# A four-layer gated cross-attention model on eight cores: attention of layers 2 to 4 with scores whose rows are the keys

## The chip, the cores and the metric

One Trainium2 chip, eight cores, one program on all of them. Each core takes two of the sixteen sequences with all the weights, and no core talks to another. The metric is the device time of the slowest core, in microseconds.

## The reference

Four layers, each a gated cross-attention and a gated mixture of eight experts. The four attentions and the four mixtures differ; layers are numbered 1 to 4 in this text and L = 0 to 3 in the code.

```python
# x: 16 x 100 x 256, ctx: 16 x 361 x 256; 16 heads
x = x + tanh(g_xattn[0]) * A0(layernorm(x), ctx, masks)   # heads of 64, masked
x = x + tanh(g_ffn[0])   * M0(layernorm(x))               # silu, top 2 of 8
x = x + tanh(g_xattn[1]) * A1(layernorm(x), ctx)          # heads of 16
x = x + tanh(g_ffn[1])   * M1(layernorm(x))               # relu, top 2
x = x + tanh(g_xattn[2]) * A2(layernorm(x), ctx)          # rope, rmsnorm of q and k
x = x + tanh(g_ffn[2])   * M2(layernorm(x))               # gelu, experts given
x = x + tanh(g_xattn[3]) * A3(layernorm(x), ctx)
x = x + tanh(g_ffn[3])   * M3(layernorm(x))               # gelu, top 1, 12 slots each

def A1(q, ctx):                                # A2, A3 alike, without the abs
    qh, kh, vh = proj(q, Wq, bq), proj(ctx, Wk, bk), proj(ctx, Wv, bv)
    scores = abs(einsum('bhsd,bhtd->bhst', qh, kh) / 4)
    attn = softmax(scores, axis=-1)
    return einsum('bhst,bhtd->bhsd', attn, vh) @ Wo.T + bo
```

## The kernel before

Each engine has a program of its own (`tensor_program`, `scalar_program`, `vector_program`, `pool_program` for GpSimd, `sync_program` for the loads), which runs in the written order and waits on counting semaphores. TensorE's results go to a ring of six PSUM banks (`RING`, tile `ring`); `unit_order` lists every unit of work that takes a bank, with the engine that empties it, and `free(name)` on TensorE waits until the unit six places earlier is emptied. Two more banks, tile `wide`, hold what is summed over many products. The stages follow each other: attention, mixture, attention and so on, with a few products for the next stage (`fillers`: its keys and values) at the seams.

Attention of layers 2 to 4 (L = 1, 2, 3). Every f32 query and key is split in bf16 parts (`PARTS` = 3) and eight of the nine products of parts (`Q_PART`, `K_PART`, `STACK` = 8) are stacked along the contraction: 8 x 16 = 128 rows in `qstack` and `kstack` (tiles `queries_or_hidden` and `keys`), so one bf16 product gives a head's scores, 100 queries by 361 keys, with f32 accuracy. The queries of the second sequence are split and stacked inside the head loop (`query_part`, `query_rest`, `query_low`, `stack_queries`). GpSimd splits the keys (`split_keys`) and, during the attention of layer 2, rotates and norms those of layer 3 (`rotate_keys`); the stack is then filled by DMA (`stack_keys`).

A core has 32 heads (two sequences of 16), and for each: `scores` (TensorE), `largest` (VectorE: the negated maximum of each query, tile `negmax`), `exponentials` (ScalarE: exp with the maximum as its bias, and the sum into `total`), `turn_probs` (TensorE: three f32 transposes of 100x121 pieces of `weights`), `keep_probsT` (VectorE or ScalarE: a copy to SBUF), and per pair of heads `mix` (TensorE: 12 products of `values` by the transposed probabilities, into `wide`). Scores run `AHEAD` = 3 heads ahead. In layer 2 ScalarE first writes absolute scores to `scores_kept` (`absolute`). After 16 heads the sums are inverted, spread (`spread_sums`) and transposed (`turn_sums`), VectorE multiplies (`attend`), and `project_group` projects with `Wo` padded to 512 rows, eight products. `keep_busy` adds products that nobody reads, so that TensorE's clock stays up: 20 before the stack of a phase, 16 behind the first scores, 2 a head. VectorE then adds the result to `x` and norms it (`add_attention`, `moments`, `norm`).

361 keys are taken as three pieces of 121 (`KP`, `STARTS`); keys covered twice have zeros in the values the second time (`no_values_twice`).

The last mixture uses six slots of expert weights; experts 4 and 5 are loaded into `keys`, `matrices` and `weights` once the attention of layer 4 no longer reads them, 6 and 7 once the first two experts are done.

Of the kernel before, what the change touches and what calls it, by code (L numbers as in the profile page):

```python
# [13 lines left out]
BF16 = mybir.dt.bfloat16  # L14
# [10 lines left out]
NT = NB * S  # L25
C = 361
CE = C + C % 2
KP = 121
STARTS = (0, 121, 240)
# [25 lines left out]
STACK = len(Q_PART)  # L55
SLOTS3_WIDTH = NB * E * GROUPS * GROUP
# [48 lines left out]
def turned_by(L, hh):  # L105

    every = (4, HEADS_ALL, 2, 2)[L]
    return "act" if hh % every == every - 1 and L != 1 else "dve"


def ahead_of(L):

    return PAIRS_AHEAD if L == 0 else AHEAD

# [9 lines left out]
AT_HIGH, AT_REST, AT_MIDDLE, AT_LOW, AT_QUERIES = 3, 4, 6, 7, 8  # L124
AT_SPREAD, AT_OUT, AT_ADD, AT_NORM, AT_XT = 16, 19, 23, 25, 27
AT_KEYS = 18
# [9 lines left out]
def unit_order():  # L136
# [4 lines left out]
    for L in range(LAYERS):  # L141
        score = [(f"s{L}.{hh}", "dve" if L == 0 else "act") for hh in range(HEADS_ALL)]
        U += score[:ahead_of(L)] + ([(f"v0.{t}.{n}", "dve") for t, n in LAST_VALUES] if L == 0 else [])
        for hh in range(HEADS_ALL):
            turned, ahead = [(f"t{L}.{hh}", turned_by(L, hh))], score[hh + AHEAD:hh + AHEAD + 1]
            if L == 0:
                ahead = score[hh + PAIRS_AHEAD - 1:hh + PAIRS_AHEAD + 1] if hh % 2 else []
            U += ahead + turned if L == 1 else turned + ahead
            U += {AT_QUERIES: stack_units(L, 1)[:1] if L else [], AT_QUERIES + 1: stack_units(L, 1)[1:] if L else [],
                  AT_SPREAD: sum_units(L, 0), AT_OUT: [] if L else [("out0.0", "dve")],  # L150
                  AT_XT: [(f"xT.f{L}.0", "act")]}.get(hh, [])
        fill, fill2 = fillers(L)
        U += sum_units(L, 1) + fill[:2] + ([] if L else [("out0.1", "dve")]) + fill[2:] + [(f"xT.f{L}.1", "act")]
# [39 lines left out]
def place(nc, stack):  # L193
# [46 lines left out]
    for n, name in enumerate(("wk", "wv")):  # L240
        M.w_high[name] = parts_over(f"{name}_high", 2048)[:, :].rearrange("p (k n) -> p k n", k=KD)
        if n == 0:
            M.q_low = heads_first(parts_over("queries_low_0", 8 * NT)[:, :])
        M.wset.append(sb(f"matrices{n}", [128, 6 * D + GROUPS * D]))
# [3 lines left out]
    M.kstack = keys[0:16 * STACK, 0:8 * NB * C].bitcast(BF16).rearrange("p (h t) -> p h t", h=HEADS)  # L248
# [17 lines left out]
    M.v = sb("values", [KP, NB * KT, D + 16])  # L266

    scores = sb("scores_kept", [128, 4 * C])
    M.masked = scores[0:S, :].rearrange("p (n t) -> p n t", n=4)
    M.kT = scores[:, :].rearrange("p (m t) -> p m t", m=KD)  # L270

    weights = sb("weights", [128, PARTS * KD * NB * C // 2])
    M.split_slot = M.wset[0][:, 0:KD * H_OF[3]], weights[:, 0:2 * H_OF[3]]
    M.probs = weights[0:S, 0:4 * C].rearrange("p (n t) -> p n t", n=4)
# [6 lines left out]
    M.qstack = shared[0:16 * STACK, 0:8 * NT].bitcast(BF16).rearrange("p (h t) -> p h t", h=HEADS)  # L281
# [8 lines left out]
    M.negmax = sb("negmax", [S, HEADS_ALL])  # L290
    M.total = sb("total", [S, HEADS_ALL])
# [37 lines left out]
    M.max_ready = steps("max_ready", [h for h in heads if h[0]])  # L329
    M.exp_ready = steps("exp_ready", [h for h in heads if h[0] < 2])  # L330
    M.values_mixed = steps("values_mixed", [(L, P) for L in range(LAYERS) for P in range(HEADS_ALL // 2)])
    M.sums_inverted = steps("sums_inverted", entries)
    M.sums_spread = steps("sums_spread", entries)
    M.attended_ready = steps("attended_ready", entries)
# [121 lines left out]
def sync_program(sp, M, A, out):  # L456
# [73 lines left out]
def tensor_program(pe, M):  # L530
# [58 lines left out]
    def matrices(L):  # L589
# [4 lines left out]
            [w[:, 6 * D:].rearrange("p (g n) -> p g n", g=GROUPS)]  # L594
# [25 lines left out]
    def stack_queries(L, b, half):  # L620
# [4 lines left out]
        out = bank(M, name)[0:16 * STACK, 0:8 * S // 2].bitcast(BF16)  # L625
# [16 lines left out]
    def scores(L, hh):  # L642
        name, (b, h) = f"s{L}.{hh}", divmod(hh, HEADS)
        l, r = M.qstack[:, h, b * S:(b + 1) * S], M.kstack[:, h, b * C:(b + 1) * C]
        fill(name, [(bank(M, name)[0:S, 0:C], l, r, True, True)])

# [14 lines left out]
    def turn_probs(L, hh):  # L661
        if L < 2:
            pe.wait_ge(M.exp_ready.sem, M.exp_ready.at((L, hh)))
        else:
            empty(f"s{L}.{hh}")
# [4 lines left out]
    def mix(L, P):  # L670

        v, w = (M.v0, 64) if L == 0 else (M.v, GROUP)
        for hh in (2 * P, 2 * P + 1):
            empty(f"t{L}.{hh}")
# [5 lines left out]
        for t in range(KT):  # L680
            for hh in (2 * P, 2 * P + 1):
# [3 lines left out]
                else:  # L685
                    out, c0 = M.wide[GROUP * (h % 4):GROUP * (h % 4 + 1), b, (h // 4) * S:(h // 4 + 1) * S], 16 * h
                op = pe.matmul(out, v[:, b * KT + t, c0:c0 + w], M.probsT[:, hh % 4, t * S:(t + 1) * S],  # L687
                               start=t == 0, stop=t == KT - 1)
        op.then_inc(M.values_mixed.sem, M.values_mixed.one((L, P)))

    def turn_sums(L, b):
        pe.wait_ge(M.sums_spread.sem, M.sums_spread.at((L, b)))
# [10 lines left out]
    def project_group(L, b, g):  # L703

        pe.wait_ge(M.attended_ready.sem, M.attended_ready.at((L, b)))
        op = pe.matmul(M.wide[0:S, b, 0:D], M.attendedT[:, g, :], matrices(L)[3][:, g, :], start=g == 0, stop=g == GROUPS - 1)  # L706
        if g == GROUPS - 1:
            op.then_inc(M.projected.sem, M.projected.one((L, b)))
# [5 lines left out]

    def attention(L):
        if L == 0:
            empty("q0.3")
# [1191 lines left out]
```

## Time and profile before

| | |
|---|---|
| plain runs | 581.37 and 595.11 us, median 588.24 |
| the profiled execution | 584.37 us |
| its span, slowest core (core 2) | 582.0 us |
| the other cores | 575.5 to 580.5 us |
| mean granted TensorE clock | 0.934 (core 2), 0.936 to 0.943 (others) |
| TensorE, VectorE, ScalarE, GpSimd busy | 89, 48, 38, 11% of the span |
| DMA | 75.7 MB, mean 130 GB/s |

Span is from the first to the last instruction of a core; the execution's own time is 2.4 us longer. The granted clock is a share of full speed, and 0.5 and 1.0 stand for the two levels, 1.2 and 2.4 GHz. In the views an engine's idle time is put down to what released it (`<-`). PE is TensorE, DVE VectorE, ACT ScalarE, POOL GpSimd, SPq the queue that issues loads. Starts in a timeline are from the span's start; two matmuls overlap, so the difference of two starts says more than a duration.

### The profile page before, as it was taken

The page shows a single profiled execution, that of the slowest core. Times are in us where ns is not written, and L with a number is a line of the kernel's source. Part 1 is how long each engine was busy: PE and PEld are TensorE (multiplying, and loading weights), DVE is VectorE, ACT ScalarE, POOL GpSimd, SP SyncE. Part 2 cuts the span into 40 slices and gives each one's busy share as a digit, 9 for nine tenths or more (in the row PEclk, how much of TensorE's full clock was granted, in tenths as well). Part 3 has the DMA queues.
Part 4 walks back from the last instruction along what each step waited for, and adds up shares of the span by engine and source line. Part 5 has one row for each costly group of instructions (what it writes and reads, how often), then busy time and mean ns, then how long its engine had stood idle before and what let it go on. Part 6 is the DMA issues. An engine that isn't in the chain of part 4 may idle for free.

```text
span 582.0 us, 9845 instructions; the slowest of 8 cores (575.5 to 582.0 us)
## 1 busy us (share of the span) xinstructions
PE 515.9 (89%) x3896; PEld 446.5 (77%) x3896; DVE 277.7 (48%) x650; ACT 222.2 (38%) x593; POOL 62.1 (11%) x49
## 2 busy tenths in 40 slices
PE   3899999799999979968999699859999999997794
PEld 3887777689999857757998577549999997775442
DVE  3767863543344587662114766343122116764521
ACT  4421754231222387722222477412121124864220
POOL 0400000500000392150000000050000000000000
PEclk9999999779999988995999799959999999999698
DMA  6621106814499900000589991000356999506080
GB/s 168 215 87 33 60 2 216 294 65 144 182 180 120 303 2 1 2 1 0 194 154 118 310 330 60 2 1 0 145 204 208 137 167 368 206 1 217 1 290 16
DMA packets 17717, 75.71 MB, mean 130 GB/s; under 512 B 3808, under 2 KB 11213, under 8 KB 12808
## 3 DMA queue, kind: packets, MB, share of 16 engines
q1 hardware_dynamic: 17672, 75.08, 47.3%
q8 instruction: 32, 0.52, 0.4%
q14 instruction: 13, 0.11, 0.1%
HBM read 66.00 MB, written 0.20 MB: 114 GB/s over the span
## 4 chain that ended last, share of the span: by engine, by line
PE 76%; DVE 11%; ACT 6%; DMA 3%; issue 3%; SPq 0%; DVEq 0%
PE ring L551 35%; PE wide L824 15%; PE ring L566 8%; PE wide L687 5%; PE wide L713 3%; PE wide L807 3%; DMA first_matrices<-in_experts 2%; PE wide L706 2%; PE ring L656 2%; ACT weights L1026 2%; DMA first_matrices<-in_wk 1%; PE ring L628 1%; DVE queries_or_hidden L1302 1%; ACT scores_kept L1011 1%; DVE negmax L1294 1%
## 5 line engine op out<-in xcount | busy, mean ns | idle before, releaser
L1562 DVE TENSOR_TENSOR queries_or_hidden<-query_parts_or_active,attended_or_weights 128x400 f32<-128x400 f32 x48 | 27.5, 575 | 102.4 <-ACT query_parts_or_active L1117 67.2
L566 PE MATMUL ring<-ident,weights 100*121 100x100 f32 x384 | 64.2, 283 | 6.3 <-ACT weights L1026 5.1
L551 PE MATMUL ring<-xnT,first_matrices 128*128 128x200 f32 x352 | 68.0, 356 | 1.9 <-ACT attended_or_weights L1089 1.2
L551 PEld LDWEIGHTS ring<-xnT,first_matrices 128*128 128x128 f32 x352 | 65.7, 206 | 3.1 <-ACT attended_or_weights L1089 2.3
L566 PEld LDWEIGHTS ring<-ident,weights 100*121 100x121 f32 x384 | 52.1, 188 | 13.6 <-ACT weights L1026 9.8
L551 PE MATMUL ring<-xnT,expert_slots 128*128 128x200 f32 x320 | 56.1, 332 | 0.0
L1294 DVE TENSOR_REDUCE negmax<-ring 100x1 f32<-100x361 f32 x96 | 48.8, 524 | 11.8 <-PE ring L551 11.4
L551 PEld LDWEIGHTS ring<-xnT,expert_slots 128*128 128x128 f32 x320 | 54.4, 190 | 0.0
L1302 DVE COPY queries_or_hidden<-ring 121x300 f32<-121x300 f32 x88 | 40.1, 463 | 21.4 <-PE ring L566 20.9
L1026 ACT ACTIVATE weights<-scores_kept,negmax 100x361 f32<-100x361 f32 x64 | 37.8, 591 | 29.1 <-DVE negmax L1291 29.1
L824 PE MATMUL wide<-queries_or_hidden,first_matrices 128*128 128x200 f32 x256 | 47.7, 344 | 0.0
L824 PEld LDWEIGHTS wide<-queries_or_hidden,first_matrices 128*128 128x128 f32 x256 | 45.7, 198 | 0.7 <-DVE queries_or_hidden L1562 0.5
L824 PE MATMUL wide<-queries_or_hidden,expert_slots 128*128 128x200 f32 x256 | 44.8, 332 | 0.0
L824 PEld LDWEIGHTS wide<-queries_or_hidden,expert_slots 128*128 128x128 f32 x256 | 43.5, 190 | 0.0
L1026 ACT ACTIVATE weights<-ring,negmax 100x361 f32<-100x361 f32 x64 | 35.9, 565 | 14.8 <-DVE negmax L1294 14.8
L1117 ACT ACTIVATE query_parts_or_active<-ring 128x400 f32<-128x400 f32 x32 | 16.1, 504 | 62.5 <-PE ring L551 62.5
L1711 POOL TENSOR_TENSOR x<-x,bo 100x512 f32<-100x512 f32 x5 | 6.4, 1279 | 304.6 <-DVE xn L1258 289.2
L687 PE MATMUL wide<-queries_or_hidden,values 121*32 121x100 f32 x576 | 34.8, 256 | 2.8 <-ACT queries_or_hidden L973 1.4
L713 PE MATMUL wide<-ident 128*128 128x112 bf16 x360 | 37.1, 223 | 0.0
L973 ACT ACTIVATE queries_or_hidden<-ring 121x300 f32<-121x300 f32 (+3 forms) x55 | 24.9, 458 | 26.3 <-PE ring L551 18.9
L713 PEld LDWEIGHTS wide<-ident 128*128 128x128 bf16 x360 | 26.0, 104 | 9.7 <-issue 7.0
L687 PEld LDWEIGHTS wide<-queries_or_hidden,values 121*32 121x32 f32 x576 | 24.1, 111 | 10.7 <-DVE queries_or_hidden L1302 5.7
(207 smaller groups left out, 787.2 us busy)
## 6 DMA issues: line engine op xcount, KB each, us to landing
first_matrices<-in_experts SPq DMA_DIRECT2D x8, 2048.0 KB, 19.7
expert_slots<-in_experts SPq DMA_DIRECT2D x6, 2048.0 KB, 21.1
keys<-weights SPq DMA_DIRECT2D x48, 180.5 KB, 16.4
first_matrices<-in_experts SPq DMA_DIRECT2D x4, 1536.0 KB, 7.8
expert_slots<-in_experts SPq DMA_DIRECT2D x4, 1536.0 KB, 12.8
first_matrices<-in_experts SPq DMA_DIRECT2D x4, 1024.0 KB, 15.0
expert_slots<-in_experts SPq DMA_DIRECT2D x4, 1024.0 KB, 13.7
matrices<-in_matrices SPq DMA_DIRECT2D x3, 1280.0 KB, 16.8
```

The costliest lines, as they stand in the source:

```text
L551: op = pe.matmul(o, l, r, start=first, stop=last)
L566: op = pe.transpose(o, i, ident[0:rows, 0:rows])
L687: op = pe.matmul(out, v[:, b * KT + t, c0:c0 + w], M.probsT[:, hh % 4, t * S:(t + 1) * S], start=t == 0, stop=t == KT - 1)
L713: pe.matmul(M.wide[:, 1, 4 * S:], M.ident16[:, :], M.ident16[:, 0:512 - 4 * S], start=True, stop=True)
L807: op = pe.matmul(M.wide[:, (n + 1) % 2, j * NT:(j + 1) * NT], ident[0:E, e:e + 1].broadcast_to([E, 128]), M.weightT[:, :], start=True, sto ...
L824: op = pe.matmul(M.wide[:, c, 0:NT], w[:, j, c * 128:(c + 1) * 128], M.hidden[:, e % 2, j, :], start=L == 2 and e == 0 and j == 0, stop=e ...
L973: act.activation(dst, src, fn, **kw).then_inc(done.sem, done.one(name))
L1026: op = act.activation(M.probs[:, hh % 4, :], source, ACT.Exp, bias=M.negmax[:, hh:hh + 1], scale=scale, accum_out=M.total[:, hh:hh + 1])
L1117: act.activation(a, bank(M, name)[:, 0:2 * NT], ACT.Gelu).then_inc(done.sem, done.one(name))
L1294: dve.tensor_reduce(M.negmax[:, hh:hh + 1], source, AX.X, ALU.max, negate=True, apply_absolute_value=L == 1)\
L1302: dve.tensor_copy(M.probsT[:, hh % 4, :], bank(M, name)[0:KP, 0:KT * S]).then_inc(done.sem, done.one(name))
L1562: dve.tensor_tensor(M.hidden[:, e % 2, 2 * u:2 * u + 2, :], a.rearrange("p (j t) -> p j t", j=2), M.weight_wide[:, e:e + 1, :].broadcast_t ...
```

## The change

Attention of layers 2 to 4 only; layer 1 keeps its way in functions of its own (`first_attention`).

- Each head's scores are computed twice. `scores` gives queries by keys as before, but only VectorE's maximum reads them, eight heads ahead (`LEAD`). `turned_scores` gives keys by queries: three products of `kstack` pieces (now 128 keys each, `KP`, `STARTS`) by `qstack`.
- The stack has six products of parts, 96 rows, and three more rows (`DEPTH` = 99): ones in `kstack`, set once by GpSimd, and in `qstack` the negated maximum in three bf16 parts. So the keys-first scores come out with the maximum subtracted.
- Per four heads (`MAXIMA`) VectorE splits four maxima with four small dependent steps (`split_maxima`), TensorE transposes the parts (`stack_maxima`), and ScalarE copies them to `qstack` (`keep_maxima`).
- `exponentials` goes from the bank to SBUF (`turned`, six buffers), in the shape that `mix` reads: no transposes, no copies, no sums.
- In layer 2 the maximum can't be subtracted ahead of the absolute value. There ScalarE takes the absolute value, TensorE spreads the maxima over 128 partitions (`spread_maxima`), and VectorE adds them (`shift`, two SBUF operands) before the exponential.
- `values` has 32 columns a head, 16 of values and ones behind them (zeros for keys counted twice), so `mix` gives the sums as a row. ScalarE copies the mixed result (`keep_mixed`), TensorE turns it (`turn_mixed`), VectorE divides (`divide`), TensorE turns it back (`turn_sums`), ScalarE copies, and `project` takes two products.
- `keep_busy` per head: 2, 1, 1 in layers 2, 3, 4. In layer 4 two loads of experts wait for other events.

```diff
-KP = 121
-STARTS = (0, 121, 240)
+KP = 128
+STARTS = (0, 128, 233)
-AHEAD = 3
-BUSY_PHASE, BUSY_FIRST, BUSY_HEAD = 20, 16, 2
+BUSY_PHASE, BUSY_FIRST = 20, 16
+BUSY_HEAD = (0, 2, 1, 1)
-Q_PART = (0, 0, 0, 1, 1, 1, 2, 2)
-K_PART = (0, 1, 2, 0, 1, 2, 0, 1)
+Q_PART = (0, 0, 0, 1, 1, 2)
+K_PART = (0, 1, 2, 0, 1, 0)
+MAX_ROW = 16 * STACK
+DEPTH = MAX_ROW + PARTS
+MAXIMA = 4
+LEAD = 8
+TURNS = 6
...
-    M.v = sb("values", [KP, NB * KT, D + 16])
+    M.v = sb("values", [KP, NB * KT, HEADS * GROUP])
...
-    sp.wait_ge(M.filled.sem, M.filled.at(f"s3.{HEADS_ALL - 1}"))
+    sp.wait_ge(M.filled.sem, M.filled.at(f"t3.{HEADS_ALL - 1}"))
     load_expert(3, SLOTS)
-    sp.wait_ge(M.filled.sem, M.filled.at(f"t3.{HEADS_ALL - 1}"))
+    sp.wait_ge(M.values_mixed.sem, M.values_mixed.at((3, HEADS_ALL // 2 - 1)))
...
+    def turned_scores(L, hh):
+        name, (b, h) = f"t{L}.{hh}", divmod(hh, HEADS)
+        rows = slice(0, MAX_ROW if L == 1 else DEPTH)
+        if hh % MAXIMA == 0:
+            empty(f"mx{L}.{hh // MAXIMA}")
+        fill(name, [(bank(M, name)[0:KP, t * S:(t + 1) * S], M.kstack[rows, h, b * C + STARTS[t]:b * C + STARTS[t] + KP],
+                     M.qstack[rows, h, b * S:(b + 1) * S], True, True) for t in range(KT)])
+
+    def stack_maxima(L, j):
+        pe.wait_ge(M.max_split.sem, M.max_split.at((L, j)))
+        name = f"mx{L}.{j}"
+        free(name)
+        out = bank(M, name)[MAX_ROW:DEPTH, 0:MAXIMA * S // 2].bitcast(BF16)
+        for n in range(MAXIMA):
+            op = pe.transpose(out[:, n * S:(n + 1) * S], M.max_parts[:, MAXIMA * j + n, 0:PARTS], M.ident16[0:S, 0:S])
+        op.then_inc(M.filled.sem, M.filled.one(name))
...
+    def attention(L):                                   # TensorE
+        keep_busy(BUSY_PHASE)
...
+        for hh in range(MAXIMA + 2):
+            scores(L, hh)
+        stack_maxima(L, 0)
+        if L == 1:
+            spread_maxima(0)
+        for hh in range(MAXIMA + 2, LEAD):
+            scores(L, hh)
+        keep_busy(BUSY_FIRST)
+        for hh in range(HEADS_ALL):
+            turned_scores(L, hh)
+            if hh + LEAD < HEADS_ALL:
...
+                scores(L, hh + LEAD)
+            j = maxima_at(hh)
+            if j:
+                stack_maxima(L, j)
+                if L == 1:
+                    spread_maxima(j)
+            if hh % 2 and hh > 1:
+                mix(L, hh // 2 - 1)
+            keep_busy(BUSY_HEAD[L])
...
+        mix(L, HEADS_ALL // 2 - 1)
+        turn_mixed(L, 1)
...
+        turn_sums(L, 1)
+        project(L, 1)
...
     def exponentials(L, hh):                            # ScalarE
+        name, probs = f"t{L}.{hh}", M.turned[:, hh % TURNS, :]
+        if L == 1:
+            act.wait_ge(M.scores_shifted.sem, M.scores_shifted.at((1, hh)))
+            act.activation(probs, M.shifted_scores[:, hh % 4, :, :].rearrange("p t q -> p (t q)"), ACT.Exp)\
+                .then_inc(M.exp_ready.sem, M.exp_ready.one((1, hh)))
+        else:
+            keep(name, probs, bank(M, name)[0:KP, 0:KT * S], ACT.Exp)
...
     def largest(L, hh):                                 # VectorE
...
+        if hh % MAXIMA == MAXIMA - 1:
+            dve.wait_ge(done.sem, done.at(name))
+            split_maxima(L, hh // MAXIMA)
+
+    def split_maxima(L, j):
+        own = slice(MAXIMA * j, MAXIMA * (j + 1))
+        parts = M.max_parts[:, own, :]
+        then(dve.tensor_copy(parts[:, :, 0], M.negmax[:, own]))
+        then(dve.tensor_tensor(M.max_rest[:, own], M.negmax[:, own], parts[:, :, 0], ALU.subtract))
+        then(dve.tensor_copy(parts[:, :, 1], M.max_rest[:, own]))
+        dve.tensor_tensor(parts[:, :, 2], M.max_rest[:, own], parts[:, :, 1], ALU.subtract)\
+            .then_inc(M.max_split.sem, M.max_split.one((L, j)))
+
+    def shift(hh):
+        j = hh // MAXIMA
+        if hh % MAXIMA == 0:
+            dve.wait_ge(M.emptied["act"].sem, M.emptied["act"].at(f"mb1.{j}"))
+        dve.wait_ge(M.emptied["act"].sem, M.emptied["act"].at(f"t1.{hh}"))
+        own, minus = M.shifted_scores[:, hh % 4, :, :], M.minus_max[:, j % 2, hh % MAXIMA, :]
+        dve.tensor_tensor(own, own, minus.unsqueeze(1).broadcast_to([KP, KT, S]), ALU.add)\
+            .then_inc(M.scores_shifted.sem, M.scores_shifted.one((1, hh)))
...
-    dve.memset(M.v[:, :, D:], 0.0)
+    dve.memset(M.v[:, :, :], 1.0)
...
     def split_keys(L):                                  # GpSimd
+        if L == 1:
+            pool.wait_ge(M.filled.sem, M.filled.at(f"s0.{HEADS_ALL - 1}"))
+            pool.memset(M.kones, ONES).then_inc(M.ones_set, 1)
+            pool.wait_ge(M.ones_set, 1)
```

## Rows read from the trace of the kernel before

**Rows 1.** The page, busy time, share and instructions of each engine

```profile
PE 515.9 (89%) x3896; PEld 446.5 (77%) x3896; DVE 277.7 (48%) x650; ACT 222.2 (38%) x593; POOL 62.1 (11%) x49
```

**Rows 2.** Timeline of TensorE, layers 2, 3, 4: start, us, engine, line, work, count

```profile
200.79 0.62 PE L551 MATMUL ring<-keys,queries_or_hidden 128*100 128x361 bf16 x3
...
246.50 0.71 PE L687 MATMUL wide<-queries_or_hidden,values 121*32 121x100 f32 x12
...
328.61 1.11 PE L551 MATMUL ring<-keys,queries_or_hidden 128*100 128x361 bf16 x3
...
367.94 0.71 PE L687 MATMUL wide<-queries_or_hidden,values 121*32 121x100 f32 x12
...
491.99 0.63 PE L551 MATMUL ring<-keys,queries_or_hidden 128*100 128x361 bf16 x3
...
529.99 0.71 PE L687 MATMUL wide<-queries_or_hidden,values 121*32 121x100 f32 x12
531.40 1.97 PE L706 MATMUL wide<-matrices,attended_or_weights 128*100 128x256 f32 x8 [0.69 <-DVE attended_or_weights L1331]
```

**Rows 3.** Timeline of TensorE, a quiet pair of heads in layer 3

```profile
340.94 0.52 PE L628 MATMUL ring<-ident,query_parts_or_active 100*128 100x100 bf16 x8
...
344.22 0.71 PE L687 MATMUL wide<-queries_or_hidden,values 121*32 121x100 f32 x12
344.87 0.27 PE L713 MATMUL wide<-ident 128*128 128x112 bf16 x2
344.97 0.52 PE L566 MATMUL ring<-ident,weights 100*121 100x100 f32 x3
345.33 0.32 PE L551 MATMUL ring<-keys,queries_or_hidden 128*100 128x361 bf16 x1
...
346.19 0.71 PE L687 MATMUL wide<-queries_or_hidden,values 121*32 121x100 f32 x12
```

**Rows 4.** Groups by line: line, operation, count, busy us, mean ns, idle before, releaser

```profile
L1562 DVE TENSOR_TENSOR queries_or_hidden<-query_parts_or_active,attended_or_weights 128x400 f32<-128x400 f32 x48 | 27.5, 575 | 102.4 <-ACT query_parts_or_active L1117 67.2
...
L1026 ACT ACTIVATE weights<-ring,negmax 100x361 f32<-100x361 f32 x64 | 35.9, 565 | 14.8 <-DVE negmax L1294 14.8
...
L1153 ACT ACTIVATE query_parts_or_active<-attended_or_weights 100x768 bf16<-100x768 f32 x12 | 10.1, 842 | 9.7 <-DVEq L1397 4.6 <-DVE attended_or_weights L1436 3.8 <-DVE attended_or_weights L1428 1.3
...
L1268 DVE MEMSET wide_values<- 2x1024 f32 x2 | 1.8, 912 | 0.5 <-DVE wide_values L1318 0.5
...
L1490 DVE TENSOR_TENSOR route_equal<-route_equal,reverse 100x16 f32<-100x16 f32 x5 | 0.9, 174 | 0.2
```

**Rows 5.** VectorE's reductions: ns least, median, most, and when

```profile
L1294 DVE TENSOR_REDUCE negmax<-ring x96: 469/523/534, 201.1 to 526.7; 100x1 f32<-100x361 f32 x96
```

**Rows 6.** Timeline of ScalarE in layer 3: a copy and the next operation

```profile
340.16 0.43 ACT L973 ACTIVATE queries_or_hidden<-ring 121x300 f32<-121x300 f32 x1
340.46 0.58 ACT L1026 ACTIVATE weights<-ring,negmax 100x361 f32<-100x361 f32 x1
```

**Rows 7.** Timelines of VectorE and GpSimd in layer 2, then VectorE in layer 3

```profile
201.14 1.85 DVE L1294 TENSOR_REDUCE negmax<-ring 100x1 f32<-100x361 f32 x4 [0.56 <-PE ring L551]
...
208.70 1.59 DVE L1436 TENSOR_TENSOR attended_or_weights<-attended_or_weights,query_parts_or_active 100x256 f32<-100x256 f32 x1
...
206.57 3.44 POOL L1740 TENSOR_TENSOR wide_values<-wide_values 121x1536 f32<-121x1536 f32 x1
...
337.05 0.41 DVE L1436 TENSOR_TENSOR attended_or_weights<-attended_or_weights,query_parts_or_active 100x256 f32<-100x256 f32 x1
```

**Rows 8.** Stretches of layer 2: busy of PE, PEld, DVE, ACT, POOL; PEclk, DMA, GB/s

```profile
198.00:216.00 18.00, 13.83 (x175) 11.04 (x173) 14.15 (x25) 12.50 (x35) 16.61 (x10) 0.97 0.23 96
216.00:222.00 6.00, 6.00 (x52) 5.19 (x51) 3.53 (x8) 4.21 (x12) 1.16 (x3) 0.53 0.01 3
222.00:228.00 6.00, 5.88 (x68) 4.75 (x68) 4.93 (x12) 5.29 (x17) 0.00 (x0) 1.00 0.00 0
```

**Rows 9.** Timeline of TensorE, last mixture: a wait for a load

```profile
569.36 1.58 PE L551 MATMUL ring<-first_matrices,queries_or_hidden 128*32 128x256 f32 x16 [1.89 <-DMA first_matrices<-in_experts]
```

More of the change, by code:

```diff
@@ L273, in place @@
     M.split_slot = M.wset[0][:, 0:KD * H_OF[3]], weights[:, 0:2 * H_OF[3]]
+    M.turned = weights[:, 0:TURNS * KT * S].rearrange("p (n t) -> p n t", n=TURNS)
     M.probs = weights[0:S, 0:4 * C].rearrange("p (n t) -> p n t", n=4)
@@ L701, in project_out, with project @@
         fill(name, [(bank(M, name)[0:S, 0:D], M.attendedT[:, m, :], M.w0["wo"][:, m, :], m == 0, m == 7) for m in range(8)])
[L703 to L708, printed above, removed]
+    def project(L, b):
+        empty(sum_units(L, b)[0][0])
+        wo = matrices(L)[3]
+        for k in range(KD):
+            op = pe.matmul(M.wide[0:S, b, 0:D], M.attendedT[:, GROUPS + k, :], wo[:, k, :], start=k == 0, stop=k == KD - 1)
+        op.then_inc(M.projected.sem, M.projected.one((L, b)))
     def keep_busy(products):
@@ L765, in attention @@
             filler(name)
-        if L == 0:
-            project_out(1)
-        else:
-            for g in range(GROUPS):
-                project_group(L, 1, g)
+        turn_sums(L, 1)
+        project(L, 1)
         for name in fill_now[2:]:
@@ L957, in tensor_program @@
     for L in range(LAYERS):
-        attention(L)
+        if L:
+            attention(L)
+        else:
+            first_attention()
         if L < 3:
@@ L1042, in roots, with first_attention @@
         inverse_root(M.rstd[:, own], M.mv[:, own, 1], M.eps[0:S, 0:1], name, M.roots_ready.sem, M.roots_ready.one(name))
+    def first_attention():
+        behind = 3
+        for hh in range(HEADS_ALL):
+            if hh >= behind:
+                keep_probsT(hh - behind)
+            masked_exponentials(hh)
+            if hh == AT_SPREAD:
+                spread_sums(0)
+            if hh == AT_SPREAD + behind:
+                keep_sums(0, 0)
+            if hh == AT_ADD + 2:
+                roots("f0", (0,))
+            if hh == AT_XT + behind:
+                keep_xT("f0", 0)
+        for hh in range(HEADS_ALL - behind, HEADS_ALL - 1):
+            keep_probsT(hh)
+        spread_sums(1)
+        keep_probsT(HEADS_ALL - 1)
+        keep_sums(0, 1)
+        for name, _ in fillers(0)[0]:
+            keep_filler(name)
+        roots("f0", (1,))
+        keep_xT("f0", 1)
     def attention(L):
-        behind = AHEAD - 1 if L == 1 else AHEAD
+        keep_maxima(L, 0)
+        query_part(L, 1, 0)
         if L == 1:
@@ L1220, in scalar_program @@
     for L in range(LAYERS):
-        attention(L)
+        if L:
+            attention(L)
+        else:
+            first_attention()
         if L < 3:
@@ L1313, in first_values, with divide @@
+    def divide(L, b):
+        name, own = f"am{L}.{b}", slice(b * HEADS, (b + 1) * HEADS)
+        filled(name)
+        mixed = bank(M, name)[0:S, :].rearrange("p (h w) -> p h w", w=GROUP)
+        then(dve.reciprocal(M.total[:, own], mixed[:, :, 16]))
+        dve.tensor_tensor(M.sums[:, 0:D].rearrange("p (h d) -> p h d", d=16), mixed[:, :, 0:16],
+                          M.total[:, own].unsqueeze(2).broadcast_to([S, HEADS, 16]), ALU.mult).then_inc(done.sem, done.one(name))
     def first_values(which):
@@ L1368, in attention @@
+    def attention(L):
+        for hh in range(MAXIMA):
+            largest(L, hh)
+        if L == 2:
+            weigh_queries(1)
+            norm_queries(1)
+        for hh in range(MAXIMA, LEAD):
+            largest(L, hh)
+        for hh in range(HEADS_ALL):
+            if L == 1:
+                shift(hh)
+            if hh + LEAD < HEADS_ALL:
+                largest(L, hh + LEAD)
+            if hh == THEN_REST:
                 query_rest(L, 1)
-            if L and hh == AT_LOW:
+            if hh == THEN_LOW:
@@ L1689, in vector_program @@
     for L in range(LAYERS):
-        attention(L)
+        if L:
+            attention(L)
+        else:
+            first_attention()
         if L < 3:
```

398 lines of the change are left out of this document (220 added, 178 removed).

## The prediction

> **What bounds the kernel now.** I read the page first: TensorE is busy 89% of the span [rows 1]. The chain that ended last is 76% TensorE, so a change is worth what it takes from TensorE's time, stage by stage. The timeline of TensorE gives the stages. From the first score to the last product with the values the attention of layer 2 takes 246.50 - 200.79 = 45.7 us, that of layer 3 367.94 - 328.61 = 39.3 and that of layer 4 529.99 - 491.99 = 38.0 [rows 2]: 123 us of 582, and only they change. Then the timeline of a quiet pair of heads in layer 3: 1.97 us from one product with the values to the next, without a gap [rows 3]. There TensorE is the bound; the stages run at 39.3 / 16 = 2.5 us a pair, so the rest is waiting and side work. The groups and timelines of VectorE and ScalarE [rows 4 to 6] say how near they are; those of VectorE and GpSimd in layer 2 show a stall of another kind [rows 7, 8].
>
> **TensorE, per head (layers 3, 4).** In [rows 3] issue times count: 12 products with the values 0.65 a pair, 2 filling products 0.10, three f32 transposes 0.36, one score 0.16. The transposes go. In their place come three bf16 products of 99x128 by 99x100; the nearest row is 8 bf16 transposes from 340.94 to 341.30, 45 ns each [rows 3], so 0.14. One filling product fewer is -0.05. The maxima add four 3-column bf16 transposes per four heads, at 45 ns again 0.05 a head. Sum: 0.98 - 0.36 + 0.14 - 0.05 + 0.05 = 0.76 us a head, 3.05 per four heads. Layer 2 keeps two filling products and spreads the maxima with one 400-column product: about 0.86.
>
> **VectorE.** Now it reduces every score (523 ns [rows 5]; 0.46 back to back, four in 1.85 [rows 7]) and copies transposed probabilities. The copies go. Four dependent steps on 100x4 are added per four heads, each behind its predecessor: a 100x16 step takes 174 ns and some 30 ns of handover [rows 4], so 4 x 0.21 = 0.85, and the first also waits for the end of the reduction. Per four heads 3 x 0.46 + 0.56 + 0.85 = 2.8 us; TensorE needs 3.05. They are near equal and wait for each other: TensorE issues the score eight heads ahead, then stops at the maxima (`stack_maxima`) until VectorE has reduced the score six ahead and split it; queued behind that stop are the products with the values, the next keys-first scores and the next scores, for which VectorE waits. Following the four-head loop: after a split VectorE has two scores (0.95), TensorE meanwhile does 0.2 + 0.65 + 0.35 before the next, then two more scores and the split: 3.2 us, at most 3.5. I take 3.3.
> In layer 2 a shift is added: 300 elements from two SBUF operands. 400 elements take 575 ns [rows 4] and 256 take 0.41 [rows 7], so 0.46, some 0.39 back to back. A head costs 0.46 + 0.39 + 0.22 = 1.07 there, above TensorE's 0.86: VectorE becomes the bound. 32 heads are 34.2; query parts, stack copy, division, residual, moments and norm add 3.4, about 37.6 us.
>
> **ScalarE.** The exponential falls from 361 elements with a sum (565 ns and the sum's reading [rows 4]) to 300 without; a 300-element copy takes 0.43 and lets the next start after 0.30 [rows 6]. Its transposed copies go, the maxima add 0.12 a head. Under 0.5 in layers 3 and 4 and about 0.9 in layer 2 (absolute values 0.32, exponential 0.32, maxima and their spread 0.25): never the bound.
>
> **Layers 3 and 4.** Opening: four reductions 2.4, split 0.85, transposes, copy by ScalarE and 16 filling products: first keys-first scores 4.6 us after the first score in layer 4, 5.5 in layer 3, where the clock is at half. Then 24 heads with a score ahead, 6 x 3.3 = 19.8; 8 without at 0.55 to 0.6, 4.2 to the start of the last product; side work that is not covered (query stacks 0.7, mixed result turned, turned back and projected 1.0, VectorE's share of the division, residual and norm about 1) 2.8. Layer 3: 32.3 against 39.3, -7.0. Layer 4: 31.4 against 38.0, -6.6. The end is now a chain over three engines: ScalarE copies 400 columns (0.5), TensorE turns four (0.4), VectorE inverts and divides (0.7), TensorE turns two (0.2), ScalarE copies (0.35), TensorE projects with two products instead of eight (0.5), with handovers 3.1 against 533.37 - 530.64 = 2.7 now [rows 2]; fillers cover the division in layer 3. +0.4 each. The smaller middle and low query copies (842 ns of ScalarE for three copies [rows 4], two now) save at most 0.5 where TensorE waits for them, counted as nothing. Less filling and a wait before the first maxima may cost clock: after gaps in layer 2 TensorE's granted clock was 0.53 from 216 to 222 us [rows 8]. From nothing to 3 us a layer; I take 0.5, since the 16 filling products stay and the loop keeps TensorE over 85% busy. Layer 3: -6.1, layer 4: -5.7.
>
> **Layer 2: the GpSimd stall.** GpSimd rotates the keys of layer 3 here: it is busy 16.6 us from 198 to 216 [rows 8]. VectorE's 100x256 subtraction of two SBUF operands, 0.41 us in layer 3, took 1.59 beside it and ended when GpSimd's 3.44 us operation from 206.57 did [rows 7]; the reductions out of PSUM never took more than 534 ns [rows 5]. So VectorE operations with two SBUF operands get through about once per GpSimd operation. Before, this stage had two such operations; after, every shift is one, and the two subtractions of every split.
> The Trainium skill says this of the hardware (SBUF — State Buffer, "SBUF: two separate sides"): VectorE and GpSimd share a port pair under an exclusive lock held for a whole instruction, and a VectorE operation with two SBUF inputs, or one in a two-port mode, needs it; the loser blocks fully. The row of 1.59 us agrees.
> Walking GpSimd's operations (0.98 to 3.44 us) from the first split at 203: with two locked steps a split, the first split ends near 205.7, the second near 213, and by 218.3 VectorE has 10 maxima, 2 splits and 3 shifts, 7.9 us of its 37.6. If the two conversions lock as well, the first ends near 210 and 5.4 us are done at 218.5. So 29.7 to 32.2 us are left: 248.0 to 250.7. The second GpSimd burst (12 products for the unit keys) adds 1.5, the last exponential 0.5, start and clock 1 to 2: last product near 252 (range 246 to 257) against 246.5: +5.5, with the tail +5.9. What bounds it from below is VectorE's own 37.6 without any stall: 239.3, a gain of 7.
> The same page gives single-source f32 copies within SBUF as two-port work, so by it the conversions lock and the layer costs 2.5 more than with free conversions, within my range.
>
> **Other edits.** Setting `values` to ones: 3072 elements; 1024 take 0.91 us [rows 4], so 2.6 where next to nothing stood, on VectorE ahead of the first values; five of six banks of cover remain, some 0.3 is left. Two additions of 256 per unit of values for one of 512: 0.1 each, behind TensorE's fillers. The memset of ones on GpSimd (5776 elements, at most 13 us at the rate of 1536 in 3.44 [rows 7]) is queued ahead of `split_keys(1)`, whose stacks are read a whole mixture later; nobody waits. 128 instead of 121 key rows: nothing, the free sizes stay. 12 instead of 16 stack transfers a layer: TensorE did not wait for them. Expert 4 of layer 4 is issued after the last keys-first scores instead of the last score, some 5 us later against the end of attention, but used 25 us after it; the DMA wait before expert 6 [rows 9] hangs on the first expert's end, and shifts along.
>
> **Sum.** The profiled execution took 584.4 us (span 582.0); the two plain runs 581.4 and 595.1, median 588.2, of which the upper is the odd one. 584.4 + 5.9 - 6.1 - 5.7 + 0.3 = 578.8; I say **579**, -0.9%.
>
> **Rivals.**
> First, **the loops close well and the stall is short**: the four-head loop at 3.05, TensorE's own work, gives another -1.5 each in layers 3 and 4, no clock loss -1, and layer 2 stays even because shifts queue little. 584.4 - 8.6 - 8.2 + 0.3 = 568. For it: in the quiet pair only issue bounds TensorE, so its queue can run dense [rows 3]; against: the stall in [rows 7]. Chance 0.28.
> Second, **the new waits give all back**: every four heads a round trip VectorE, TensorE, ScalarE, TensorE (split, transposes, copy, scores) is paid in full, 4.2 us instead of 3.3: +5.4 in each of layers 3 and 4, 590. The lead of eight heads speaks against, ring of six banks for it. Chance 0.12.
> Third, **slower: the clock falls in layer 2 and stays low through much of the attention**. TensorE is now idle through most of 203 to 218, and behind it is only 0.86 / 1.07 = 80% busy. At half clock a head costs it 1.7 us, more than VectorE's 1.07: 32 heads 54 us and opening, +12, and with openings of layers 3 and 4 at half, +3 each over my figure, 597. It decides if the clock does not come back within some ten heads. Against: at half clock TensorE is fully busy, and the stretch after 222 is at 1.00 again [rows 8]. Chance 0.10.
> The forecast (572 to 587) has 0.50.
>
> **How the numbers follow.** About 2% is what a measurement of this kernel can tell from no change: 572.7 and 596.1. Faster: the first rival and the low edge of the forecast, 0.32. Slower: most of the third rival, 0.10. Within: 0.58. Range 567 to 592: from the first rival to the second, leaving out the third and the extremes.
>
> **What would show it.** Right: no f32 transposes of `weights` in layers 2 to 4; three keys-first products per head at about 0.14; in layer 2, shifts of 1 to 3 us beside GpSimd and 0.47 after, VectorE busiest, TensorE waiting for VectorE at the maxima, last product near 252 counted from an unchanged start; in layers 3 and 4, 32 us from first score to last product. Wrong: shifts of 0.47 beside GpSimd, granted clock of 0.5 past the openings, TensorE waiting for ScalarE in the loops, or the stack transfers ending last.

## The result and the profile after

The changed kernel takes 598.64 us (median of 11 runs, 596.98 to 614.28), the kernel before 590.9 (10 runs, 581.18 to 608.15). The ratio is 1.0267, 95% interval 1.0238 to 1.0296: slower by 2.7%, where 579 was forecast and 592 was the upper end of the range. The profiled execution took 598.89 us, span 597.1 on core 1. In some executions the cores of a die have a lower clock already ahead of the changed stages; where an experiment's profile had such dies, only its cores whose layer 2 starts before 203.5 us are compared, by medians of their stages and spans (594.7 us for the changed kernel).

The page, as in [rows 1]:

```profile
PE 514.6 (86%) x3924; PEld 438.8 (73%) x3924; DVE 286.0 (48%) x723; ACT 204.4 (34%) x497; POOL 67.5 (11%) x50
```

TensorE is as busy as before (514.6 against 515.9 us) in a span 15 us longer: the loss is waiting and slow clock, not work. Its timeline on core 1 gives the stages as [rows 2] did before, first score and last product with the values of layers 2, 3 and 4, then the projection of layer 4:

```profile
199.77 1.09 PE L577 MATMUL ring<-keys,queries_or_hidden 96*100 96x361 bf16 x6
...
271.14 1.22 PE L740 MATMUL wide<-weights,values 128*32 128x100 f32 x12
...
354.12 2.02 PE L577 MATMUL ring<-keys,queries_or_hidden 96*100 96x361 bf16 x6
...
388.55 0.71 PE L740 MATMUL wide<-weights,values 128*32 128x100 f32 x12
...
514.24 1.09 PE L577 MATMUL ring<-keys,queries_or_hidden 96*100 96x361 bf16 x6
...
546.81 0.71 PE L740 MATMUL wide<-weights,values 128*32 128x100 f32 x12
...
550.44 1.34 PE L771 MATMUL wide<-matrices,attended_or_weights 128*100 128x256 f32 x4 [0.49 <-ACT attended_or_weights L1057]
```

Layer 2 takes 71.4 us (45.7 before), layer 3 34.4 (39.3), layer 4 32.6 (38.0). The medians of the eight cores are 68.7, 34.0 and 32.6 against 45.6, 39.3 and 38.0. So layers 3 and 4 gave 5.3 and 5.4 us, and layer 2 took 23.1. Its stretches on core 1 (busy time of PE, PEld, DVE, ACT, POOL, then the granted clock):

```profile
198.00:204.00 6.00, 2.86 (x47) 2.40 (x44) 4.38 (x7) 0.83 (x1) 5.95 (x5) 0.92 0.00 0
204.00:222.00 18.00, 11.21 (x86) 7.59 (x86) 14.14 (x27) 7.88 (x18) 11.75 (x8) 0.50 0.00 1
...
234.00:246.00 12.00, 10.01 (x86) 6.59 (x84) 7.37 (x22) 6.87 (x19) 1.32 (x4) 0.50 0.00 0
```

From 204 us on no engine fills a stretch, and the clock is at its lower level, 1.2 GHz, where [rows 8] was back at 1.00 after 222 us. Two things are seen here. First the opening, VectorE's splits of the first two groups of maxima and a shift, and one of the GpSimd operations beside them:

```profile
202.02 1.53 DVE L1445 CAST max_parts<-negmax 100x4 bf16<-100x4 f32 x1
203.59 0.91 DVE L1446 TENSOR_TENSOR max_rest<-negmax,max_parts 100x4 f32<-100x4 f32 x1
204.52 0.93 DVE L1447 CAST max_parts<-max_rest 100x4 bf16<-100x4 f32 x1
205.48 0.17 DVE L1448 TENSOR_TENSOR max_parts<-max_rest,max_parts 100x4 bf16<-100x4 f32 x1
...
209.02 0.16 DVE L1446 TENSOR_TENSOR max_rest<-negmax,max_parts 100x4 f32<-100x4 f32 x1
209.21 2.61 DVE L1447 CAST max_parts<-max_rest 100x4 bf16<-100x4 f32 x1
...
211.94 2.07 DVE L1458 TENSOR_TENSOR scores_kept<-scores_kept,queries_or_hidden 128x300 f32<-128x300 f32 x1
...
209.02 2.78 POOL L1936 TENSOR_TENSOR wide_values<-wide_values 128x1536 f32<-128x1536 f32 x1
```

TensorE at the same time, the transposes of these maxima and what they waited for:

```profile
205.71 0.49 PE L689 MATMUL ring<-ident,max_parts 100*3 100x100 bf16 x4 [4.85 <-DVE max_parts L1448]
```

The same steps take 0.17 (conversion and subtraction) and 0.46 us (shift) once GpSimd is still; TensorE stands idle for 4.85 us, and from 204 us on its clock is at 0.50. Second, the loop behind it. One group of four heads on core 1, all engines (start, us, engine, line; idle time in brackets):

```profile
228.92 0.34 PE L689 MATMUL ring<-ident,max_parts 100*3 100x100 bf16 x4 [0.51 <-DVE max_parts L1448]
...
229.76 0.50 ACT L1057 ACTIVATE queries_or_hidden<-ring 3x400 bf16<-3x400 bf16 x1
...
230.31 0.51 PE L577 MATMUL ring<-queries_or_hidden,keys 3*128 3x400 bf16 x1 [1.05 <-ACT queries_or_hidden L1057]
230.75 1.22 PE L740 MATMUL wide<-weights,values 128*32 128x100 f32 x12
...
232.06 0.46 PE L577 MATMUL ring<-queries_or_hidden,keys 96*128 96x100 bf16 x3
...
232.62 0.42 ACT L1057 ACTIVATE scores_kept<-ring 128x300 f32<-128x300 f32 x1 [1.19 <-PE ring L577]
...
233.07 0.47 DVE L1458 TENSOR_TENSOR scores_kept<-scores_kept,queries_or_hidden 128x300 f32<-128x300 f32 x1 [2.56 <-ACT scores_kept L1057]
...
234.28 0.52 DVE L1434 TENSOR_REDUCE negmax<-ring 100x1 f32<-100x361 f32 x1
...
234.84 0.17 DVE L1445 CAST max_parts<-negmax 100x4 bf16<-100x4 f32 x1
...
236.26 0.49 PE L689 MATMUL ring<-ident,max_parts 100*3 100x100 bf16 x4
```

It is one closed trip. The transposed maxima go to ScalarE, back to TensorE for the spread, behind which stand the product with the values and the next keys-first scores; these go to ScalarE for the absolute value, then to VectorE, which has waited 2.56 us. VectorE's order puts `shift(hh)` ahead of `largest(hh + 8)`, so scores that have long been in their banks are reduced only then, then split, and TensorE can transpose again. The group before 236.26 takes 7.34 us at a mean clock of 0.60, the next, all at 0.50, 7.15. This is the second rival's trip, with the spread and the shift added, and in layer 2 rather than 3 and 4.

### The profile page after: what moved, and what is told of

Its sections match the earlier page's. It is cut to its first block, busy times and chain, and to the rows that moved or that the text cites. A ratio compares the mean times of both kernels' runs of the same rounds, so it can differ in the third digit from the quotient of the medians.

```text
span 597.1 us, 9820 instructions; the slowest of 8 cores (586.4 to 597.1 us)
## 1 busy us (share of the span) xinstructions
PE 514.6 (86%) x3924; PEld 438.8 (73%) x3924; DVE 286.0 (48%) x723; ACT 204.4 (34%) x497; POOL 67.5 (11%) x50
## 4 chain that ended last, share of the span: by engine, by line
PE 72%; DVE 15%; ACT 6%; DMA 3%; issue 3%; DVEq 0%; SPq 0%; ACTq 0%
PE ring L577 35%; PE wide L905 15%; PE wide L740 7%; PE ring L592 4%; PE wide L777 3%; DVE negmax L1434 3%; PE wide L888 2%; DMA first_matrices<-in_experts 2%; PE ring L708 1%; ACT scores_kept L1057 1%; PE ring L654 1%; PE wide L771 1%; DMA first_matrices<-in_wk 1%; DVE route_equal L1676 1%; DVE max_parts L1447 1%
## 5 line engine op out<-in xcount | busy, mean ns | idle before, releaser
L1434 DVE TENSOR_REDUCE negmax<-ring 100x1 f32<-100x361 f32 x96 | 47.5, 526 | 10.1 <-PE ring L577 9.8
L905 PEld LDWEIGHTS wide<-queries_or_hidden,first_matrices 128*128 128x128 f32 x256 | 45.6, 198 | 0.7 <-DVE queries_or_hidden L1749 0.5
L577 PE MATMUL ring<-queries_or_hidden,keys 99*128 99x100 bf16 (+2 forms) x296 | 36.7, 241 | 10.3 <-ACT queries_or_hidden L1057 10.3
L1057 ACT ACTIVATE queries_or_hidden<-ring 3x400 bf16<-3x400 bf16 (+5 forms) x55 | 27.8, 506 | 48.9 <-PE ring L577 21.1
L740 PE MATMUL wide<-weights,values 128*32 128x100 f32 x576 | 42.9, 290 | 1.9 <-ACT weights L1106 1.7
L777 PE MATMUL wide<-ident 128*128 128x112 bf16 x296 | 38.7, 250 | 0.0
L740 PEld LDWEIGHTS wide<-weights,values 128*32 128x32 f32 x576 | 30.7, 127 | 9.1 <-ACT weights L1106 4.2
L577 PE MATMUL ring<-keys,queries_or_hidden 96*100 96x361 bf16 (+1 forms) x112 | 35.8, 394 | 0.1
L577 PEld LDWEIGHTS ring<-queries_or_hidden,keys 99*128 99x128 bf16 (+2 forms) x296 | 24.4, 116 | 14.1 <-ACT queries_or_hidden L1057 11.9
L1057 ACT ACTIVATE weights<-ring 128x300 f32<-128x300 f32 x64 | 24.7, 420 | 14.9 <-PE ring L577 14.7
L1745 DVE TENSOR_TENSOR query_parts_or_active<-query_parts_or_active,attended_or_weights 128x200 f32<-128x200 f32 x32 | 11.7, 366 | 37.3 <-ACT query_parts_or_active L1242 35.7
```

The lines of the kernel that those rows point to most:

```text
L577: op = pe.matmul(o, l, r, start=first, stop=last)
L740: op = pe.matmul(out, v[:, b * KT + t, c0:c0 + w], probs, start=t == 0, stop=t == KT - 1)
L777: pe.matmul(M.wide[:, 1, 4 * S:], M.ident16[:, :], M.ident16[:, 0:512 - 4 * S], start=True, stop=True)
L905: op = pe.matmul(M.wide[:, c, 0:NT], w[:, j, c * 128:(c + 1) * 128], M.hidden[:, e % 2, j, :], start=L == 2 and e == 0 and j == 0, stop=e ...
L1057: act.activation(dst, src, fn, **kw).then_inc(done.sem, done.one(name))
L1434: op = dve.tensor_reduce(M.negmax[:, hh:hh + 1], bank(M, name)[0:S, 0:C], AX.X, ALU.max, negate=True, apply_absolute_value=L == 1)
```

## The experiments

Three theories: the trip and its waits; the clock (long because slow, slow because of gaps); GpSimd's lock on VectorE. Of the first four kernels 4 to 6 cores each are compared.

**Gaps filled** in layer 2.

```diff
 stack_maxima(L, j)
 if L == 1:
+    keep_busy(20)
     spread_maxima(j)
```

> The changed kernel with 20 more filling products in layer 2, between the transposes of four maxima and the product that spreads them, where TensorE stands still some 1.1 us for ScalarE's copy. In the changed kernel the attention of layer 2 takes 71.4 us from the first score to the last product, at a mean granted clock of 0.60. Theory C (the low clock is what makes layer 2 long, and the gaps keep it low): the clock comes back, the stage falls to 50 to 58 us, the kernel by 12 to 20 us to some 583. Theory W (the waits themselves are the length: TensorE behind VectorE's split and ScalarE's copy, whatever the clock): the products lie in time that is waited anyway or lengthen it, the stage stays at 69 to 76 us. Theory G (GpSimd's lock on VectorE): no change, 70 to 72 us.

Span 586.5 us; layer 2 64.2 to 65.0 us at a clock of 0.87. The clock rose from 0.70 and the stage shrank by 4.2 us of 23, which falls between the two theories' ranges. The transposes of maxima on core 3, all at full clock, stand 5.86 us apart:

```profile
229.21 0.34 PE L689 MATMUL ring<-ident,max_parts 100*3 100x100 bf16 x4 [0.56 <-DVE max_parts L1449]
235.07 0.34 PE L689 MATMUL ring<-ident,max_parts 100*3 100x100 bf16 x4 [0.56 <-DVE max_parts L1449]
```

The changed kernel itself has such a group on core 5, at a clock of 1.00 without the extra products:

```profile
228.38 0.34 PE L689 MATMUL ring<-ident,max_parts 100*3 100x100 bf16 x4 [0.55 <-DVE max_parts L1448]
...
234.25 0.34 PE L689 MATMUL ring<-ident,max_parts 100*3 100x100 bf16 x4 [0.56 <-DVE max_parts L1448]
```

So the trip takes 5.87 us per four heads at 2.4 GHz and 7.15 at 1.2, the clock adds 1.3, and the 20 products cost next to nothing where they stand.

**The spread issued behind the product with the values.**

```diff
     stack_maxima(L, j)
-    if L == 1:
-        spread_maxima(j)
 if hh % 2 and hh > 1:
     mix(L, hh // 2 - 1)
+if j and L == 1:
+    spread_maxima(j)
```

> The changed kernel with the product that spreads the maxima of layer 2 issued after the products with the values of the same head, so that they cover ScalarE's copy. Theory W: the 1.1 us of each of eight groups goes, -8 us, and the clock stays low elsewhere: stage 62 to 65 us. Theory C: with the gap closed the clock also comes back in most of the stage: 48 to 56 us, the kernel at 576 to 584. Theory G: -8 us at most.

Span 588.2 us; layer 2 61.4 to 63.2 us at 0.75 to 0.78: 6.0 less, more than 20 filling products gave, and at a lower clock than theirs. Some groups of four now take 5.10 us at full clock.

**Six filling products a head** (`BUSY_HEAD` 6 for layer 2).

> The changed kernel with six filling products a head instead of two in layer 2, outside the gaps. At full clock four more cost 0.2 us a head, 6 us, at half 0.37 a head, 12 us. Theory C: TensorE's share of busy time rises outside the gaps and the clock may come back: stage 55 to 66 us, less than 71. Theory W: the products lie on TensorE's path: 77 to 83 us. Theory G: as W.

Span 590.8 us; layer 2 66.8 to 69.9 us at 0.78 to 0.85. A higher clock, and no gain; but four more products a head take time of their own (6 us at full clock by the estimate above) and may have used up what the clock gave, so this run does not tell the theories apart.

**No rotation by GpSimd:** the rotation and norm of layer 3's keys are left out (three settings keep the signals).

> The changed kernel with GpSimd's rotation and norm of layer 3's keys left out (three small settings keep the signals; layer 3 then reads keys that are not rotated). Theory G: VectorE's first two splits and first shifts take 0.17 and 0.47 us, not 1 to 2.6, which takes 8 to 12 us off the opening, and that is most of the loss: stage 50 to 60 us. Theory C: the opening has shorter gaps, -8 to -12, and the clock falls less or later, but the gap in every group of four stays, so the clock stays low from there: stage 58 to 64. Theory W: -8 to -12 by the opening alone, 59 to 63 us.

Span 590.2 us; layer 2 59.9 to 62.6 us at 0.67 to 0.79: 6.4 less, at a clock about as low as before (0.59 to 0.74). The lock is a part of its own.

**Maxima first** (VectorE).

```diff
-if L == 1:
-    shift(hh)
 if hh + LEAD < HEADS_ALL:
     largest(L, hh + LEAD)
+if L == 1:
+    shift(hh)
```

> In layer 2 VectorE reduces the score eight heads ahead before it shifts this head, instead of behind it; nothing else is changed. The theory of the serial trip: every four heads in layer 2 the engines wait for each other in one closed loop, split of four maxima, transposes on TensorE, copy on ScalarE, spread on TensorE, product with the values, keys-first scores, absolute value, shift, reduction, shift, reduction, split, 7.15 us at half clock; with the reductions ahead of the shifts one absolute value and one or two shifts leave it, 0.9 to 1.3 us of every four heads, and seven such groups make layer 2 6 to 9 us shorter, 58 to 63 us in place of 66.5 to 71.4. The theory of the clock: the order on VectorE changes nothing of TensorE's activity by itself, less than 3 us. The theory of GpSimd's lock: only the opening counts, less than 2 us.

599.47 us, ratio to the kernel before 1.027 (1.017 to 1.037); layer 2 66.0 to 70.0 us, median 67.1: 1.6 less. The theory of the trip said 6 to 9, and fails here as stated. By the order of TensorE's program the next heads' scores stand behind the spread, which would close the same trip whichever way round VectorE is; this was not tried by itself.

**Maxima later** (TensorE and ScalarE, layer 2: at `hh % 4 == 2` instead of 1).

> In layer 2 TensorE's transposes of the split maxima and their spread come one head later (behind the third head of a group of four, not the second), so the reductions that they need were issued a head earlier, while the first shift that reads them comes two heads on. The theory of the serial trip: the wait of TensorE for the split goes nearly away, the trip to ScalarE and back for the spread stays; layer 2 shrinks by 8 to 14 us, to 54 to 62. If TensorE's clock is what holds the layer long and the gaps only keep it low, the result is about that of the earlier run with the spread moved (61 to 63 us). GpSimd's lock alone: less than 2 us.

597.2 us, ratio 1.0231 (1.0167 to 1.0296); layer 2 64.9 to 69.8 us, median 65.8. Quiet groups fall to 5.30 us at full clock, but the group in GpSimd's time rises to 12 us, and cores that drop to half clock again need 7.26. Below the 8 to 14 expected.

**Both, and the spread a head later than the transposes.**

```diff
 if j:
     stack_maxima(L, j)                    # at hh % 4 == 2
-    if L == 1:
-        spread_maxima(j)
+if L == 1 and maxima_at(1, hh - 1):       # at hh % 4 == 3
+    spread_maxima(maxima_at(1, hh - 1))
```

> Both together, and the spread one head behind the transposes: no engine of layer 2 waits for a trip over two others. The theory of the serial trip: TensorE's 0.86 and VectorE's 1.07 us a head are what is left, 34 to 38 us for 32 heads, and the opening beside GpSimd some 10: layer 2 47 to 53 us at a clock over 0.85, the whole 578 to 585 us. If the layer stays above 58 us, GpSimd's lock or ScalarE's own order is the larger part and the serial trip was only one of several.

Runs from 585.55 us, ratio 1.0049 (1.0014 to 1.0084). Layer 2 is 55.3 to 56.2 us on all eight cores: 13.0 less, where the single edits gave 1.6, 2.9 and 6.0, but over the 47 to 53 expected. On core 5 the clock is 1.00 from 222 to 246 us, with the two filling products of the changed kernel. There the transposes of maxima and VectorE's reductions that waited:

```profile
229.27 0.34 PE L691 MATMUL ring<-ident,max_parts 100*3 100x100 bf16 x4
234.07 0.34 PE L691 MATMUL ring<-ident,max_parts 100*3 100x100 bf16 x4
...
229.37 0.53 DVE L1441 TENSOR_REDUCE negmax<-ring 100x1 f32<-100x361 f32 x1 [0.32 <-PE ring L579]
...
232.12 0.53 DVE L1441 TENSOR_REDUCE negmax<-ring 100x1 f32<-100x361 f32 x1 [0.21 <-PE ring L579]
...
234.18 0.53 DVE L1441 TENSOR_REDUCE negmax<-ring 100x1 f32<-100x361 f32 x1 [0.32 <-PE ring L579]
```

and the busy times of a stretch (PE, PEld, DVE, ACT, POOL, clock):

```profile
228.00:240.00 12.00, 9.93 (x139) 7.06 (x140) 10.85 (x30) 10.10 (x28) 5.82 (x10) 1.00 0.01 1
```

4.80 us per four heads, and VectorE is 90% busy: now it is the fullest engine, as the forecast had it, but not a bound by itself, since in these 4.81 us it still waits 0.53 for TensorE's scores.

**Layer 2 by the old way**, layers 3 and 4 by the new one: queries-first scores only, absolute value, exponential with the maximum as bias, f32 transposes, copies; six products of parts and sums from the columns of ones.

```diff
 def attention(L):
+    if L == 1:        # three engines; old order, scores 3 heads ahead
+        old_attention(L)
+        return
```

> Layer 2 by the way of the kernel before (queries-first scores only, absolute value, exponential with the maximum as bias, f32 transposes, copies by VectorE), but with six products of parts and the sums from the columns of ones; layers 3 and 4 by the new way. If the whole loss lies in how layer 2 is computed, layer 2 takes 43 to 46 us, layers 3 and 4 keep their 32 to 34 and the kernel takes 571 to 577 us, a ratio of 0.975 to 0.985. If something else of the change costs (values with ones, the tail, the loads), layer 2 or the stretches between stay longer and the time is over 580.

Runs of 569.09 to 585.92 us, ratio 0.9766 (0.9685 to 0.9847): faster than both kernels, though the interval leaves open whether it is by 2%. Layer 2 42.8 to 46.1 us, median 43.0, at 0.96; layer 3 34.5, layer 4 32.6. The whole loss lay in how layer 2 is computed. Its products with the values on core 0, once GpSimd's first work is done:

```profile
216.34 0.71 PE L748 MATMUL wide<-queries_or_hidden,values 128*32 128x100 f32 x12
...
218.44 0.71 PE L748 MATMUL wide<-queries_or_hidden,values 128*32 128x100 f32 x12
...
220.28 0.71 PE L748 MATMUL wide<-queries_or_hidden,values 128*32 128x100 f32 x12
```

1.84 to 2.10 us a pair is 3.7 to 4.2 per four heads: less than the new way's best, 4.80.

**Both trips opened and no rotation** (as above, layer 3's keys left out).

> The kernel with both trips opened, and GpSimd's rotation and norm of layer 3's keys left out (three small settings keep the signals, so the keys of layer 3 are wrong and the output is not the reference's). What the GpSimd lock still costs: in the kernel with both trips opened the stage of layer 2 takes 55.7 us, of which the first two groups of four heads take 16 us from the first transposes of maxima to the third; later groups 4.80 us. If the lock is the rest of the opening, those two groups fall to 10 or 11 and the stage to 48 to 50.5 us. If it is the keys-first opening itself (eight scores, two splits, trips over ScalarE), the stage stays over 53.

On four cores layer 2 is 47.0 to 49.3 us, median 48.5 at 0.89, and the spans are 569 to 577 us. The first two groups fall from 16 us to between 11.0 and 12.5, the next three stay at 4.80. The lock costs 7.2 us of the stage, near the 6.4 that leaving out the rotation gave with the trip closed.

**One filling product in layer 2** of the version with the old way (`BUSY_HEAD` 1).

> The kernel with layer 2 by the old way, with one filling product a head in layer 2 in place of two. In its quiet part TensorE sets the pace (1.84 us a pair), a filling product takes 0.05, so 32 of them are at most 1.6 us: layer 2 41.5 to 43 us in place of 43.0 and the kernel 0 to 1.6 us shorter, if the clock holds. If the clock needs them, layer 2 is 1 to 5 us longer, and its clock falls from 0.96 to 0.9 or less.

On six cores layer 2 is 42.4 to 49.2 us at 0.96 to 0.78, median 46.2, span 569.7 (565.1 with two): on five of them the clock is lower and the stage 3 us or more longer than 43.0. That is what was expected if the clock needs the two products, but it is not shown: this run was on another chip, and core 2 of the version with two products also took 46.1 us, at 0.89.

**The kernel before without filling** in layer 2.

```diff
-if L:
+if L > 1:
     keep_busy(BUSY_HEAD)
```

> The kernel before, with no filling products among the heads of layer 2 (those ahead of the stack and behind the first scores stay). What the clock costs in a stage that has no serial trip. If the clock stays, layer 2 takes 42 to 45.5 us in place of 45.5, since 64 products of 0.05 us are gone. If low activity lets the clock fall and it stays low, layer 2 takes 50 to 60 us at a clock of 0.6 to 0.8, which is what the third rival said of the changed kernel; the gain or loss of clock alone would then be seen without any of the new waits.

On four cores layer 2 is 43.0 to 44.9 us at 0.89 to 0.92, against 45.6 at 0.93. So less filling by itself does not bring the clock down in a stage without the trip. With the run before this one it is not settled when filling products hold the clock and when not.

## Why the prediction was wrong

**The step that failed** is the term of layer 2, "+5.9", and in it "VectorE becomes the bound" at 1.07 us a head. It was made from each engine's busy time, with the lock on top. For layers 3 and 4 I had walked the loop of waits engine by engine; for layer 2, where spread, absolute value and shift make the trip longer, I had not. The runs take the 68.7 us of layer 2 apart, by medians:

| | us | forecast |
|---|---|---|
| both trips opened, no rotation | 48.5 | 38.5 (239.3 - 200.8) |
| GpSimd's lock (55.7 - 48.5) | 7.2 | 8.7 to 11.4 (248.0 to 250.7, less 239.3), 1.5 for the second burst |
| the trip, with the clock that it lowers (68.7 - 55.7) | 13.0 | start and clock 1 to 2 |

The first row is mis-sized too, by 10 us, though its 1.07 us a head was right: of 4.81 us VectorE's own work is 4.28, which is 4 x 1.07. What a sum of busy times left out is its waits (0.53 of 4.81), the first trip and the last eight heads, where no engine is full. Without the rotation the seven stretches between transposes of maxima take 36.95 us on core 2, and 28 heads at 1.07 are 30.0. The floor had hidden this: it made the new way without the lock look 7 us faster than the old way, and it is 3 us slower than the old way with the lock (48.5 against 45.6).

**The third rival** gave 597, near the 598.6 measured, but by luck: its 3 us more in each of layers 3 and 4 did not come, and layer 2 took more than its sum. Its picture was right (half clock past the opening), its reason only in part: fillers that raise the clock to 0.87 give back 4.2 of 23 us, and opening the trips brings the clock back unaided. What spoke against it, "at half clock TensorE is fully busy", was false: 10.01 of 12 us at a clock of 0.50, since a slower clock lengthens the trip itself. With the trip closed at a clock of 0.87 layer 2 takes 64.5 us, with both trips open at 0.81 to 0.88 55.7: so 8.8 of the 13.0 us are the waits at a like clock, and some 4 the clock. In a quiet group alone the clock is the larger half: 7.15 to 5.87 by the clock, 5.87 to 4.80 by the order.

**The lock** was right as a mechanism: the first split ended at 205.65, 5.9 us after the first score (forecast 205.7, 4.9 after it, or 210 if conversions lock), the second at 212.02 ("near 213"). A shift took 2.07 and 0.82 us beside GpSimd. What was open there is decided: the conversions lock as well, 1.53, 0.93 and 2.61 us against 0.17. The last began at 209.21 and ended at 211.82, GpSimd's operation ran from 209.02 to 211.80. For conversions that lock the walk had the first split end near 210, so that it ended at the figure for free ones is luck: its four steps took 3.63 us in all, less than the walk gave them. The Trainium skill (SBUF — State Buffer, "SBUF: two separate sides") gives the lock as exclusive for a whole instruction and counts f32 copies inside SBUF among the operations that take it; this trace agrees, for copies to bf16 of four columns. The Trainium skill (same section) also lets the winner be whichever starts first; the conversion that began 0.19 us behind GpSimd's operation and ended 0.02 us behind it agrees.

**Layers 3 and 4** came as forecast: -5.3 and -5.4 us for -6.1 and -5.7. In layer 4 four heads take 3.18 us (3.3 forecast). The tail was mis-sized: 4.97 us from the last product with the values to the end of the projection in layer 4, against 533.37 - 529.99 = 3.38 before, +1.6 for +0.4. From the last product of layer 2 to the first score of layer 3, and from layer 3 to layer 4, the medians grew alike, 83.6 us for 82.1 and 125.7 for 124.1.

**ScalarE** "never the bound" holds as busy time, and misled: TensorE waited for it 10.3 us at the spreads of layer 2 alone.

**Other edits**: setting `values` took 2.62 us (2.6 forecast) and moved nothing: layer 2 started 1.0 us earlier than before on the slowest cores. The stack transfers and the experts' loads ended nothing new; the wait of [rows 9] is 1.27 us where it was 1.89.

## What to carry to other kernels

Where a change adds a value that goes round several engines, write each engine's order down for one group and walk it until it closes: its length is a floor beside every engine's busy time, and one instruction ahead of another in a queue can close it. Open it at every engine at once, as the single openings were worth 1.6 to 6.0 us here and all together 13.0. And apply a new way stage by stage: the new scores paid 5.3 us a layer where they come out of the bank shifted (layers 3, 4), and cost even in the best form tried here where VectorE has to shift them (layer 2).

## What the hardware showed beyond what I expected

A conversion of 100x4 elements, 0.17 us alone, took up to 2.61 beside GpSimd. On core 1 TensorE stayed at the lower clock through 12 us in which it was busy for 10.01 and waited 0.7 and 1.3 us for its two spreads. With the trips opened it ran at the upper one while busy for 9.93 of 12, and on core 5 of the changed kernel at the upper one through a group of 5.87 us in which it was busy for 3.80 and waited 1.05 for the spread. What let it come back there and not on core 1 stays open.
